# Causal attention and feed-forward layer on 8 cores: raw transposed keys from superblock 4 on, eight early staging buffers, token loads on SP's queue

**Profiler page.** How to read it: one execution, slowest core, us unless ns; L and a number is a source line. 1 busy time by engine, 2 the same in 40 slices (tenths; PEclk the granted TensorE clock), 3 DMA queues, 4 the chain that set the end, 5 groups by cost and what they waited for, 6 DMA issues and landing times.

```text
span 1732.6 us, 39703 instructions; the slowest of 8 cores (1708.8 to 1732.6 us)
## 1 busy us (share of the span) xinstructions
PE 1536.7 (89%) x13316; PEld 1230.8 (71%) x13316; DVE 786.2 (45%) x1627; ACT 724.4 (42%) x1654; POOL 125.7 (7%) x226
## 2 busy tenths in 40 slices
PE   4765559798989999999999999999999999999984
PEld 1454447576867878778787787888788788778862
DVE  1543635553635454462626444435443533343343
ACT  2446465433434435343444443444344333333432
POOL 3111111000000000000010000010000000000000
PEclk9987889899999999999999999999999999999997
DMA  7565675845464558484683792695585177447610
GB/s 205 168 201 152 183 182 168 222 147 147 150 216 157 197 168 265 141 264 151 198 245 142 233 318 70 214 298 160 197 275 212 74 260 246 153 159 254 236 58 25
DMA packets 71778, 325.31 MB, mean 188 GB/s; under 512 B 9135, under 2 KB 9263, under 8 KB 49056
## 3 DMA queue, kind: packets, MB, share of 16 engines
q1 hardware_dynamic: 39168, 209.73, 37.0%
q0 software_dynamic: 32416, 113.03, 21.1%
HBM read 262.78 MB, written 58.20 MB: 185 GB/s over the span
## 4 chain that ended last, share of the span: by engine, by line
PE 73%; DMA 8%; DVE 6%; ACT 5%; issue 4%; DVEq 3%; ACTq 1%; POOL 0%; SPq 0%; POOLq 0%
PE psS L1306 22%; PE psO L1331 22%; PE psE L1468 6%; PE psE L1351 6%; PE psE L1408 6%; PE psE L1282 5%; DMA s_xs<-xkv 2%; DMA vscr<-s_xk 1%; PE psE L1255 1%; DMA s_xs<-wkt 1%; DMA s_xs<-wfc 1%; DVEq L1017 1%; DMA s_xs<-wqt 1%; PE psE L1479 1%; PE psE L1437 1%
## 5 line engine op out<-in xcount | busy, mean ns | idle before, releaser
L1306 PE MATMUL psS<-s_qp,s_ktile 128*128 128x256 bf16 (+1 forms) x4352 | 554.9, 272 | 37.2 <-ACT s_ptb L774 21.9
L1331 PE MATMUL psO<-s_ptb,s_vtile 128*128 128x256 bf16 (+1 forms) x4352 | 560.2, 273 | 24.8 <-DVE s_ptb L1007 18.4
L1306 PEld LDWEIGHTS psS<-s_qp,s_ktile 128*128 128x128 bf16 x4352 | 413.7, 99 | 117.6 <-issue 43.9
L1331 PEld LDWEIGHTS psO<-s_ptb,s_vtile 128*128 128x128 bf16 x4352 | 420.4, 99 | 80.9 <-issue 27.9
L774 ACT ACTIVATE s_ptb<-psS,s_cst 128x256 bf16<-128x256 f32 (+1 forms) x544 | 253.4, 468 | 345.5 <-PE psS L1306 325.2
L1027 DVE TENSOR_TENSOR s_acc<-s_acc,s_ptb 128x256 f32<-128x256 f32 (+1 forms) x528 | 220.3, 417 | 303.6 <-ACT s_ptb L774 258.2
L1071 DVE SCALAR_TENSOR_TENSOR s_av<-psE,s_sc_a,s_cbc 128x512 f32<-128x512 f32 x60 | 45.1, 752 | 161.7 <-PE psE L1408 161.3
L1468 PE MATMUL psE<-s_bw,s_xnT 128*128 128x512 bf16 x488 | 117.1, 383 | 1.5 <-ACT s_xnT L855 1.5
L1408 PE MATMUL psE<-s_wfc,s_hT 128*128 128x512 bf16 x480 | 113.4, 379 | 2.1 <-DVE s_cbc L959 2.1
L1351 PE MATMUL psE<-s_yb,s_wv 128*128 128x256 bf16 x960 | 114.6, 273 | 0.0
L1351 PEld LDWEIGHTS psE<-s_yb,s_wv 128*128 128x128 bf16 x960 | 93.8, 98 | 10.9
(11 more groups left out here) (183 smaller groups left out, 1250.4 us busy)
## 6 DMA issues: line engine op xcount, KB each, us to landing
s_ktile<-kscr SPq DMA_DIRECT2D x84, 1024.0 KB, 6.8
s_vtile<-vscr SPq DMA_DIRECT2D x84, 1024.0 KB, 10.0
s_xs<-xkv POOLq DMA_DIRECT2D x64, 512.0 KB, 6.6
s_xb<-xq POOLq DMA_DIRECT2D x32, 512.0 KB, 7.8
out<-s_xb POOLq DMA_DIRECT2D x32, 512.0 KB, 4.0
vscr<-s_xk SPq DMA_DIRECT2D x48, 256.0 KB, 8.7
kscr<-s_ks SPq DMA_DIRECT2D x48, 256.0 KB, 7.1
yscr<-s_xh POOLq DMA_DIRECT2D x15, 512.0 KB, 3.5
```

The source lines that it names most:

```text
L1306: mm = e.matmul(out=bank_of(b)[:, lo:256], lhsT=ktile[:, ko:ko + 128], rhs=qp[:, qo + lo:qo + GQ], start=c == 0, stop=c == NCH - 1)
L1331: mm = e.matmul(out=psO[:, c * GQ + lo:(c + 1) * GQ], lhsT=vtile[:, vo:vo + 128], rhs=pt_ap(m, lo), start=ms == 0 and c % 2 == 0, stop=las ...
```

**Starting point.**

- profiled execution, its time: 1734.17 us
- span of its slowest core (core 0): 1732.6 us
- spans of all cores: 1708.8 to 1732.6 us
- mean granted TensorE clock, share of full: 0.965 on core 0
- TensorE matmul busy: 1536.7 us (89%)
- VectorE, ScalarE, GpSimd busy: 786.2, 724.4, 125.7 us
- DMA moved: 325.31 MB, mean 188 GB/s

**Reference program.**

```python
# x: (4, 8192, 1024) float32; all weights 1024 x 1024 but for the small ones
def _L0_attn_ref(x, Wq, Wk, Wv, Wfc, bfc, gamma, beta):
    q = jnp.einsum('bnd,dk->bnk', x, Wq)
    k = jnp.einsum('bnd,dk->bnk', x, Wk)
    v = jnp.einsum('bnd,dv->bnv', x, Wv)
    scores = jnp.einsum('bnk,bmk->bnm', q, k) * (1.0 / np.sqrt(1024))
    scores = jnp.where(causal, scores, -jnp.inf)
    att = jax.nn.softmax(scores, axis=-1)
    out = jnp.einsum('bnm,bmv->bnv', att, v)
    out = _layer_norm(out + v, gamma, beta)
    return jnp.einsum('bnv,vo->bno', out, Wfc) + bfc

# _L0_ffn_ref: x @ base_W.T + base_b, a shared pair of rank 16, and six routed
# pairs of rank 16 with softmax gates, of which the top 2 are kept
x = x + _layernorm(_L0_attn_ref(_layernorm(x), ...))
x = x + _layernorm(_L0_ffn_ref(_layernorm(x), ...))
```

**Patch.** Keys: from superblock 4 on the kernel no longer normalises, transposes and stores keys. The host hands in a second copy of the tokens, transposed within each tile (xkt, float32), and one DMA on GpSimd's queue (stage kc) converts a superblock of it to bfloat16 in the key scratch in DRAM. The mean of a token falls out of the scores because each Wk chunk is centred when it is loaded (bn_stats, bn_aggr and a subtraction on VectorE in place of a cast), and a key's inverse deviation (rk) becomes the per-partition scale of the exponential; 1/32 moves into A. Superblocks 0 to 3 keep their normalised keys and their TensorE transposes.

Queries: from superblock 4 on they are not read back from the key scratch. The inverse deviations of the own tiles, and mean times inverse deviation, go by VectorE into rq, by DMA to rscr, back as a broadcast into tmp (rl), and GpSimd computes xh = xkt*r - mean*r in two operations for each half (xq).

Loads: the order of all staged items is taken from ORDER, SP's queue issues all of them but lb (a cast of 113 rows, still GpSimd's), and up to lb they go round eight slots (the three of xs, two of xb, and av, hT, sq before their first use), after it round three. The stores of superblocks 0 to 3 are issued in g = 2 and 3 (ds), some tiles are prepared in another order, odd superblocks take the diagonal block second, and EPI gets one more empty turn.

```diff
 XS = 3
+XSE = 8
+AV_SLOT, HT_SLOT, SQ_SLOT = 5, 6, 7
...
-ITEMS = []
-for _c in range(NCH):
-    ITEMS += [("wq", _c), ("wk", _c)]
-ITEMS += [("x", t) for t in range(12)]
-ITEMS += [("wv", c) for c in range(NCH)]
-ITEMS += [("x", t) for t in range(12, 16)]
-ITEMS += [("wf", c) for c in range(NCH)]
-ITEMS += [("x", t) for t in range(16, 20)]
-ITEMS += [("bw", c) for c in range(NCH)]
-ITEMS += [("lb", 0)]
-ITEMS += [("x", t) for t in range(20, 64)]
-NTH = {it: n for n, it in enumerate(ITEMS)}
-
+SRCS = {"wq": "wqt", "wk": "wkt", "wv": "wv", "wf": "wfc", "bw": "basewt", "x": "xkv"}
...
        ["x0", "a2"], ["n0", "a3"], ["r0", "v1"], ["m0"], ["x1", "t0"],
-       ["n1"], ["r1"], ["m1"], ["t1"], ["s"], ["gt"], [], ["w"], ["f0"],
+       ["n1"], ["r1"], ["m1"], ["t1"], ["s"], ["gt"], [], [], ["w"], ["f0"],
...
-    return kbs[::-1] if g % 2 == 1 else kbs
+    if g % 2 == 0:
+        return kbs
+    kbs = kbs[::-1]
+    return [kbs[1], kbs[0]] + kbs[2:]
...
         for lag, st in ((3, "pt"), (2, "pb"), (1, "pr"), (0, "pa")):
-            if 0 <= k - lag < n:
+            if 0 <= k - lag < n and (st != "pt"
+                                     or tiles[k - lag] < 4 * NDIR):
                 e.append((st, 0, tiles[k - lag]))
         out.append(e)
...
+def own(s):
+    return [4 * s, 4 * s + 2]
+
+
+def other(s):
+    return [4 * s + 1, 4 * s + 3]
+
+
 def prep_of(g):
-    nth = lambda k: [NTH[k, c] for c in range(NCH)]
-    sb = lambda *k: x_entries([4 * i + j for i in k for j in range(4)])
+    nth = lambda k: [(k, c) for c in range(NCH)]
+    xe = lambda *t: x_entries(sum(t, []))
+    kc = lambda s: [[("kc", 0, s)]]
+    sbt = lambda s: [4 * s + j for j in range(4)]
     if g == 0:
-        return sb(1)
+        return xe(sbt(1))
     if g == 1:
-        return sb(2) + w_entries(nth("wv"))
+        return xe(sbt(2)) + w_entries(nth("wv"))
     if g == 2:
-        return sb(3) + w_entries(nth("wf"))
+        return ([[("ds", 0, 0)]] + xe(sbt(3), own(4)) + [[("ds", 0, 1)]]
+                + w_entries(nth("wf")) + kc(4))
     if g == 3:
-        return sb(4) + w_entries(nth("bw") + [NTH["lb", 0]])
+        return ([[("ds", 0, 2)]] + xe(other(4), own(5)) + [[("ds", 0, 3)]]
+                + w_entries(nth("bw") + [("lb", 0)]) + kc(5))
     if g == 4:
-        return sb(5, 6)
+        return kc(6) + xe(other(5), own(6), other(6))
     if g + 2 < NG:
-        return sb(g + 2)
+        return kc(g + 2) + xe(own(g + 2), other(g + 2))
     return []
 
 
 def schedule():
 
     out = []
-    for c in range(2 * NCH):
-        out.append(("pc", 0, c))
+    for c in range(NCH):
+        out += [("pc", "wq", c), ("pc", "wk", c)]
     out.append(("A0", 0, 0))
     xe = x_entries(list(range(4)))
     for k in range(8):
         out.append(("A1", 0, k))
-        if k < len(xe):
-            out.extend(xe[k])
+        if k:
+            out.extend(xe[k - 1])
     out.append(("xh", 0, 0))
...
-            if g and n == len(steps) // 2:
-
-                if g + 1 < NG:
-                    out.append(("xh", g + 1, 0))
+            if g and g + 1 < NDIR and n == len(steps) // 2:
+                out.append(("xh", g + 1, 0))
+            if NDIR <= g + 1 < NG:
+                if n == len(steps) // 4:
+                    out.append(("rl", g + 1, 0))
+                for u in range(2):
+                    if n == (u + 2) * len(steps) // 4:
+                        out.append(("xq", g + 1, u))
...
+
+XSEQ = [t for st, _, t in ORDER if st == "pa"]
+XPOS = {t: n for n, t in enumerate(XSEQ)}
+
+
+def item_of(tag):
+
+    if tag[0] in ("pa", "pb"):
+        return ("x", tag[2])
+    return (tag[1], tag[2])
+
+
+ITEMS = [item_of(tag) for tag in ORDER if tag[0] in ("pa", "pc", "ws")]
+NTH = {it: n for n, it in enumerate(ITEMS)}
+NEARLY = NTH["lb", 0] + 1
+
+
+def stage_slots():
+
+    slots, nth, after_, seen = [], [], {}, {}
+    for n in range(len(ITEMS)):
+        s = n % XSE if n < NEARLY else (n - NEARLY) % XS
+        if s in seen:
+            after_.setdefault(seen[s][-1], []).append(n)
+        nth.append(len(seen.setdefault(s, [])))
+        seen[s].append(n)
+        slots.append(s)
+    return slots, nth, after_, {s: len(v) for s, v in seen.items()}
+
+
+SLOT, SLOT_NTH, LOADS_AFTER, SLOT_USES = stage_slots()
+LB_SLOT = SLOT[NTH["lb", 0]]
 MBASE = [sum(4 * (k + 1) for k in range(g)) for g in range(NG)]
 BANKS = ("S0", "S1", "O0", "O1", "O2", "O3", "E0", "E1")
 A1_BANKS = ("S0", "S1", "O0", "O1", "O2", "O3", "S0", "S1")
...
-        ks = sb("ks", [128, 2 * D], BF16)
+        xqf = sb("xqf", [128, D], F32)
+        rk = sb("rk", [128, 64], F32)
+        rq = sb("rq", [128, 8], F32)
...
             return ptb[:, off + lo:off + GQ]
 
         def xs_ap(n):
-            return xs[:, (n % XS) * D:(n % XS + 1) * D]
+            s = SLOT[n]
+            if s < XS:
+                return xs[:, s * D:(s + 1) * D]
+            if s < XS + XB:
+                return xb[:, (s - XS) * D:(s - XS + 1) * D]
+            if s == AV_SLOT:
+                return av[:]
+            return (hT if s == HT_SLOT else sq)[:].bitcast(F32)
+
+        def in_sem(n):
+            if ITEMS[n][0] == "lb":
+                return lb_in
+            return xs_in[SLOT[n]]
+
+        def xs_landed(e, n):
+            if ITEMS[n][0] == "lb":
+                e.wait_ge(lb_in, 16)
+                return
+            k = SLOT_NTH[n]
+            if LB_SLOT == SLOT[n] and n > NTH["lb", 0]:
+                k -= 1
+            e.wait_ge(in_sem(n), 16 * (k + 1))
+
+        def load(e, n):
+            kind, c = ITEMS[n]
+            if SLOT_NTH[n]:
+                e.wait_ge(xs_free[SLOT[n]], SLOT_NTH[n])
+            if kind == "lb":
+                e.dma_start(out=xs_ap(n)[0:NH, :],
+                            in_=dr["lb"]).then_inc(in_sem(n), 16)
+            else:
+                e.dma_start(out=xs_ap(n),
+                            in_=dr[SRCS[kind]][c]).then_inc(
+                                in_sem(n), 16)
+
+        def staged_out(e, *slots):
+
+            for k in slots:
+                e.wait_ge(xs_free[k], SLOT_USES[k])
+
+        def frees_item(tag):
+
+            return tag[0] in ("pb", "pc") or (
+                tag[0] == "wd" if tag[1] == "wf" else tag[0] == "ws")
 
         def xb_ap(g, qb):
...
-                    ring = slice((ms % 2) * D, (ms % 2 + 1) * D)
-                    if stage == "pb" and sbk >= NDIR:
...
+                    if stage in ("pb", "pc", "ws", "wd") and frees_item(tag):
+                        for k in LOADS_AFTER.get(NTH[item_of(tag)], ()):
+                            if ITEMS[k][0] != "lb":
+                                load(e, k)
+                    if stage == "pb":
+                        sbk, pos = ms // 4, XPOS[ms]
+                        cols = slice((ms % 4) * D, (ms % 4 + 1) * D)
+                        ring = slice((pos % 2) * D, (pos % 2 + 1) * D)
+                        if sbk >= NDIR:
+                            e.wait_ge(xk_rdy, pos + 1)
+                            e.dma_start(out=vscr[sbk][:, cols],
+                                        in_=xk[:, ring]).then_inc(
+                                            vst_out[pos % 2], 16)
+                        if sbk >= NDIR and ms % 4 == 2:
+                            o = (sbk % 2) * 4
+                            e.wait_ge(rq_rdy, 2 * (sbk + 1 - NDIR))
+                            with nc.allow_non_contiguous_dma(
+                                    reason="row factors, four a token"):
+                                e.dma_start(
+                                    out=rscr[sbk].rearrange("k p -> p k"),
+                                    in_=rq[:, o:o + 4]).then_inc(
+                                        rs_out[sbk % 2], 16)
+                    elif stage == "ds":
+                        s = ms
+                        e.wait_ge(xk_rdy, 4 * (s + 1))
                         e.dma_start(
-                            out=vscr[sbk],
-                            in_=vtile[:, sbk * 4 * D:(sbk + 1) * 4 * D],
-                        ).then_inc(dir_out[sbk], 16)
-                        e.wait_ge(ks_rdy, ms + 1)
+                            out=vscr[s],
+                            in_=vtile[:, s * 4 * D:(s + 1) * 4 * D],
+                        ).then_inc(dir_out[s], 16)
+                        e.wait_ge(ks_rdy, 4 * (s + 1))
                         e.dma_start(
-                            out=kscr[sbk],
-                            in_=ktile[:, sbk * NCH * KT:(sbk + 1) * NCH * KT],
-                        ).then_inc(dir_out[sbk], 16)
+                            out=kscr[s],
+                            in_=ktile[:, s * NCH * KT:(s + 1) * NCH * KT],
+                        ).then_inc(dir_out[s], 16)
+                    elif stage == "rl":
+                        k = g - NDIR
+                        e.wait_ge(rs_out[g % 2], 16 * (k // 2 + 1))
+                        if k:
+                            e.wait_ge(xq_rdy, 2 * k)
+
```

(179 more changed lines are left out.)

155 lines of the change are left out of this document (56 added, 99 removed).

**Predicted.** TensorE was taken to set the pace from 400 us on and to be fed too slowly before. Sum: 1732 - 30 - 20 - 8 - 8 + 3 + 2 = 1671 us, 8 times in 10 between 1648 and 1703 us.

**After the run.** The edit cost 2.1% of the run time.

The changed kernel takes 1770.28 us (median of 4 runs, 1758.89 to 1784.6) beside 1733.14 us for the kernel before: a ratio of 1.0214, 95% interval 1.0136 to 1.0293. It is 37 us slower where 1671 us, 62 us faster, were predicted. The profiled execution took 1768.6 us, the span of its slowest core (core 1) is 1767.1 us, and the granted clock over the cores is 0.942 to 0.953 (core 0 before: 0.965).

The account below looks back on a forecast made before the run.

Parts of the forecast that it names:

- the chain of factors, broadcast and GpSimd products: Ahead of each query projection from superblock 4 on: mostly fits into superblocks of 60 us and more; 2 us allowed.
- The gain of the transposes: TensorE from superblock 4 on: 384 transposes go, 30.4 us of work, plus 20 of 24.3 us waiting for VectorE's tile.
- The start: First 44 us, 16 weight chunks: eight loads in flight instead of three may save 8 of 25.2 us of waits.
- the statistics: After the last Wk chunk: two statistics of 0.69 us and a short aggregation add 2 to 3 us.
- The early tiles: Tiles still transposed: about 18 us of TensorE's early waits, of which half, 8 us, may go with eight loads in flight.
- The 12 conversions: Conversions from DRAM to DRAM, listed among what comes, with no time given.
- The rival: GpSimd's in-order queue delivers queries late, 6 us TensorE idle at each of 12 superblocks, no early saving: 1754 us; slower 0.05.

**Why the prediction was wrong.**

**The main cause.** From superblock 4 on the changed kernel sends the row factors of the queries through DRAM. Each of these 12 stores is 2 KB in 512 pieces of 4 bytes, and from 5 to 20 us behind it the 16 DMA engines of core 0 move 55 to 157 GB/s (median 118), where with the stores left out they move 125 to 320 (median 264) at the same places. Tokens, keys, values and stores on the same queue then come late: tokens land after 14.2 us instead of 6.6 before, and after 7.9 us with 11 of the 12 stores left out. Put alone into a kernel of 1671.3 us these stores made it 1733.7 us; with 11 of the 12 left out the changed kernel went from 1770.3 to 1718.4 us. So they cost 52 to 62 us (51 to 60 by the ratios), more than the whole loss of 37 us. Why small pieces slow the other packets of the engines stays open.

**The step that failed: the chain of factors, broadcast and GpSimd products was priced at 2 us.** It costs 99 us: with queries read from the key scratch the kernel took 1671.3 us, against 1770.3. The prediction priced it as a latency that fits into superblocks of 60 us and more. It nearly does fit: the slowest core's TensorE waits for a late query once in the whole run, for 10.4 us, and that wait too is gone with 11 of the 12 factor stores left out. What was missed is what the chain does to others while it runs. In steps, each leaving out more than the one above it:

| left out, one after the other | us | ratio to the kernel before |
|---|---|---|
| nothing (the changed kernel) | 1770.3 | 1.0214 |
| 11 of 12 factor stores | 1718.4 | 0.9922 |
| and 31 of 32 parts of GpSimd's products | 1699.8 | 0.9832 |
| and the rest of the query path | 1671.3 | 0.9653 |

The products are the second item, 16 to 19 us: GpSimd's 48 operations of about 2.4 us hold VectorE's operations with two inputs in SBUF, and its normalisations too. Two additions of 0.43 us each lasted 4.72 us beside two products, the mean addition 463 ns instead of 417, and with the products cut to 32 columns 417 again. A normalisation of a token tile, 0.81 us, took up to 2.84 us, and with the cut products 0.93 us at most; the statistics kept their 0.69 us. The Trainium skill's page "Advanced Engine Details and Errata", section GPSIMD Details, says that GpSimd shares a read and a write interface with VectorE and conflicts with VectorE instructions that have two SBUF inputs or run in a 2-port perf mode. The additions and the statistics agree with that; whether the normalisations ran in such a mode no run here shows.

The last 28 us (1699.8 to 1671.3) are the float32 query tiles of 24 times 512 KB, the 12 broadcasts, the one store left, VectorE's factors and the waits between them, less the 12 loads of queries from the key scratch that replace them; they were not taken apart.

**The gain of the transposes: borne out, as far as the runs show it.** The prediction took off 30 us for TensorE's work on 384 transposes and 20 us for their waits. Without the query path TensorE is busy for 1511.3 us of 1668.4 on the slowest core, against 1536.7 of 1732.6 before, so 25 us less work and 39 us less idle time (the start and the early tiles, below, are in these 39). Its waits for tiles to transpose fell from 48.4 to 17.2 us over the run, but its waits for VectorE's masks rose from 18.4 to 30.3 us beside them. No run removed the transposes alone. In the changed kernel only 6 us of the work show (1531.1): its granted clock is 0.942 to 0.953 over the cores where it was 0.962 to 0.970, and a score matmul takes 274 ns in the mean instead of 272. So some 20 of the 99 us that the query path costs (1531.1 less 1511.3) are the same number of matmuls taking longer, at a granted clock of 0.948 in place of 0.962 on the slowest cores; the sum had no such term.

**The start: right in size, in part by luck.** The prediction took off 8 us for eight loads in flight and added 3 for the statistics. The first scores begin at 68 us instead of 76, so 8 us in all. TensorE's waits for the weight chunks, from which the 8 us were to come, fell only from 25.2 to 22.7 us on core 0. And eight buffers are not the only way to the gain: the kernel before with nothing but its loads on SP's queue, still three in flight, begins its scores at 70 us, and the changed kernel with its loads back on GpSimd's queue, eight in flight, at 69 us.

**The early tiles: right in size.** For the tiles that are still transposed the prediction took off 8 us of some 18 us of waits. These waits were 24.1 us (18 took the 24.3 us of the whole run out of a total up to 350 us) and are 16.8 us now, 7 us less. The lines, before and changed:

```profile
L1255 PE MATMUL psE<-s_identb,s_vtile 128*128 128x128 bf16 x128 | 11.4, 242 | 24.1 <-DVEq L996 24.1
L1425 PE MATMUL psE<-s_identb,s_vtile 128*128 128x128 bf16 x128 | 10.9, 235 | 16.8 <-DVEq L1157 16.8
```

At superblock 3 the kernel is only 9 us ahead (202 us, before 211), 8 of them from the start; without the query path it is 19 us ahead (192 us). Superblock 3 then loses them: it takes 80 us against 62 before. That is the work of the factor stores again, of which the first two are issued at 166 and 228 us on core 0: with the whole query path out superblock 3 takes 62 us, and with the 12 stores put back alone 82 us; with the first store alone and the rest of the path in place it takes 71. In the chain of waits of core 0 a token load issued at 174.6 us takes 31.9 us, a store of xk issued at 209.9 us 14.8 us, and the load of a float32 query tile issued at 239.7 us 22.0 us.

**Two more items that the sum did not hold.** The 12 conversions were named and given no price. Without them the changed kernel took 1748.4 us, so 22 us, while the factor stores are there; what they cost without the stores was not tried. Moving the loads to SP's queue costs 0 to 9 us by itself in the kernel before (ratio 1.0026, 0.9999 to 1.0052, with lb left on GpSimd's queue). In the changed kernel, with the stores in it, putting them back on GpSimd's queue gave 20 us (1750.1 us): tokens then no longer stand behind a factor store in the same queue (11.1 us to landing instead of 14.2), though the DMA engines are still shared. That the queue matters only with the stores is the reading of the two runs together, not of a run of its own.

**The rival** named was late delivery of the queries by GpSimd's queue, 6 us at each of 12 superblocks, 1754 us. It had the right place and the right side, but not the way: a late query held the slowest core's TensorE once, for 10.4 us, and the early gain did come. The 5% given to a slower kernel was far too low for a path that adds four kinds of work to each superblock (a factor store, a broadcast, float32 loads, products), none of them priced from a row.

That the kernel without the query path takes 1671 us, the predicted time, does not prove the sum term by term, and is in part luck: that kernel still has the conversions, for which the sum had no price, and reads its queries raw.

**What to carry to other kernels.**

Count the pieces of a DMA, not its bytes: a store of 2 KB in 512 pieces of 4 bytes cost about 5 us of the whole kernel each time, by slowing the other transfers on the same engines; the layout of the scratch (who transposes, the store or the reader) decides how many pieces there are, though no run here tried the other layout. When work goes to an idle engine, ask which operations of its neighbours it will hold before counting it as free. And price every new transfer of a side path from a row, even if its latency fits into its slack many times over.

**What the runs showed of the hardware.**

- Twelve stores of 512 pieces of 4 bytes: the DMA rate falls from 187 to 322 GB/s ahead of them to 55 to 157 GB/s from 5 to 20 us behind the issue; in two of the deepest cases from 307 to 59 and from 309 to 73, at a busy share of 1.04 and 1.15 where it had been 0.88 and 0.87. The Trainium skill's page "DMA: Bandwidth & Descriptors", section Queues, rings and completion order, says that each DMA engine takes turns between its queues, packet by packet. Here the turn-taking did not shield GpSimd's queue altogether: with the factor stores put in alone its stores of out landed after 5.3 us (4.0 without) and its loads of xq after 9.7 us (8.0), while its key conversions (11.6 us, 12.0 without) and its stores of y (3.1, 3.3) were no later.
- 113 rows of 4 KB on SP's queue took 20.7 us, on GpSimd's 4.5 us, and the three loads behind could only be issued over 20 us. 452 KB in 20.7 us are 22 GB/s, where 16 engines move some 308 in busy stretches, 19 each. This fits what the Trainium skill says on the same page, section Why a DMA increments its semaphore by 16 and not by 1: a DMA issued from a hardware queue runs on the largest number of engines up to 16 that divides the slowest dimension of both its sides, here 113 rows, and 113 has no divisor up to 16 but 1. Which engines moved it the trace does not show.
- A VectorE operation with two SBUF inputs that meets one of GpSimd's products ends just behind it: additions of 0.425 us took up to 2.9 us, and a product of one column 2.25 us, ending at 543.83 us where GpSimd's ended at 543.81. Normalisations of a tile (one tile input, 0.81 us) were held too, up to 2.84 us; statistics kept their 0.69 us, and of VectorE's operations of 0.75 us with an input in PSUM 11 met a product in the changed kernel (core 1), none longer than 0.752 us.
- ScalarE's exponential of 128x256 with a scale for each partition takes 563 ns (mean of 288), with a constant scale 473 ns (mean of 224). No run took apart what this costs the kernel.
